# Delta rule as a wavefront over four batches, grams by 32-row tiles, transposes kept from the diagonal-block stage

## The reference, cut to what the change touches

A decoder layer on 32 sequences of 128 tokens by 128 features. The part at issue is the chunked delta rule: 4 heads of width 32, 4 chunks of 32 tokens.

## Time and profile before

| what | us |
|---|---|
| time before, median of 3 (1744.81 to 1747.6) | 1745.74 |
| the profiled execution's own time | 1740.73 |
| its span | 1738.8 |
| diagonal blocks, first to last copy of blocks | 132.8 to 212.0 |
| filters and inverses, TensorE or VectorE busy | about 214 to 357 |
| delta rule, first clearing of its buffers to last copy out | 357.9 to 557.6 |
| delta rule, first rest product to last copy out | 371.4 to 557.6 |
| granted TensorE clock, 180 to 200 / 240 to 320 / 400 to 540 | 0.83 / 0.50 / 0.91 to 1.00 |
| TensorE busy, each 20 us from 380 to 540 | 19.5 to 19.6 |

### The profile page before, as it was taken

How to read it: one execution, slowest core, us unless ns; L and a number is a source line. 1 busy time by engine, 2 the same in 40 slices (tenths; PEclk the granted TensorE clock), 3 DMA queues, 4 the chain that set the end, 5 groups by cost and what they waited for, 6 DMA issues and landing times. The chain is left out here.

```text
span 1738.8 us, 28438 instructions
## 1 busy us (share of the span) xinstructions
PE 1378.6 (79%) x8772; PEld 919.8 (53%) x8772; DVE 1083.7 (62%) x1747; ACT 730.9 (42%) x2236; POOL 441.9 (25%) x469
## 2 busy tenths in 40 slices
PE   4976669989997069304788888778888877999999
PEld 3645569967776058303455555423333324566667
DVE  4434389323334911574577777659999972777776
ACT  1345411112223134211588888556666632422321
POOL 1222222233231000312000000038888880000000
PEclk9998755579999579657699999879999996999999
DMA  2001154500000000003000000000000003000000
GB/s 85 0 0 24 31 163 125 189 10 11 10 12 7 0 3 0 0 2 98 6 0 0 0 0 0 25 0 0 1 0 1 0 0 110 1 7 12 6 6 18
DMA packets 59309, 41.94 MB, mean 24 GB/s; under 512 B 36801, under 2 KB 54337, under 8 KB 58689
## 3 DMA queue, kind: packets, MB, share of 16 engines
q0 software_dynamic: 4608, 16.78, 3.2%
q1 hardware_dynamic: 15266, 16.75, 3.0%
q10 hardware_dynamic: 39392, 7.88, 2.2%
HBM read 35.10 MB, written 6.29 MB: 24 GB/s over the span
## 5 line engine op out<-in xcount | busy, mean ns | idle before, releaser
L1308 ACT ACTIVATE exp_scores<-p_score,neg_score_max 128x128 f32<-128x128 f32 x512 | 182.2, 385 | 28.2 <-DVE neg_score_max L1371 28.2
L1549 PE MATMUL p_slots_in<-logits,x_slots_in 128*128 128x512 f32 x256 | 134.1, 615 | 29.7 <-ACT x_slots_in L1614 22.5
L1793 PEld LDWEIGHTS p_y<-slots_out,exp_t 128*128 128x128 f32 x1024 | 130.8, 192 | 38.3 <-issue 30.9
L1825 ACT ACTIVATE exp_t<-p_comb 128x512 f32<-128x512 f32 x128 | 76.4, 597 | 162.7 <-PE p_comb L1784 162.7
L1541 PE MATMUL p_logit<-phi_t,x_slots_in_t 128*128 128x512 f32 x256 | 135.2, 617 | 1.0 <-ACT x_slots_in_t L1585 0.5
L1782 PE MATMUL p_comb<-x_t,phi_t 128*128 (+1 forms) x256 | 132.6, 600 | 1.7 <-POOL slot_sel L1772 1.7
L1499 POOL TENSOR_TENSOR logits<-logits,slot_max 128x2048 f32<-128x2048 f32 x32 | 116.5, 3641 | 63.6 <-DVE neg_expert_max L1638 39.9
L1793 PE MATMUL p_y<-slots_out,exp_t 128*128 128x128 f32 x1024 | 131.2, 275 | 0.0
L474 PE MATMUL p_fir<-v_flipped,toeplitz 128*128 128x32 f32 x512 | 110.9, 401 | 14.5 <-DMA toeplitz<-in_fir_taps 14.5
L474 PEld LDWEIGHTS p_fir<-v_flipped,toeplitz 128*128 128x128 f32 x512 | 109.9, 332 | 19.5 <-DMA toeplitz<-in_fir_taps 15.9
L1638 DVE TENSOR_REDUCE neg_expert_max<-logits 128x32 f32<-128x2048 f32 x32 | 119.2, 3724 | 0.0
(11 more groups left out here) (260 smaller groups left out, 2802.6 us busy)
## 6 DMA issues: line engine op xcount, KB each, us to landing
toeplitz<-in_fir_taps POOLq DMA_DIRECT2D x32, 512.0 KB, 5.6
expert_w<-in_expert_w SPq DMA_DIRECT2D x1, 4096.0 KB
x_res<-in_x SPq DMA_DIRECT2D x4, 512.0 KB, 11.4
scratch_blocks<-diag_blocks ACTq DMA_DIRECT2D x32, 64.0 KB, 1.8
low<-scratch_blocks SPq DMA_DIRECT2D x1, 2048.0 KB, 8.9
scratch_inv<-inv SPq DMA_DIRECT2D x1, 2048.0 KB, 10.4
inv_blocks<-scratch_inv ACTq DMA_DIRECT2D x64, 32.0 KB, 1.8
mask<-in_mask SPq DMA_DIRECT2D x4, 512.0 KB, 7.0
```

Source lines behind the costliest of these rows:

```text
L1308: ins = act.activation(e[:, u, h, :], p_s[k][:, j * S:(j + 1) * S], ACT.Exp, bias=nmx[:, u, h:h + 1], accum_out=sm[:, u, h:h + 1])
L1549: mm = pe.matmul(p_x[q][:, :], xs[:, (v - USE) % 2, :], lg[:, (v - USE) % NL, 512 * q:512 * q + 512], start=False, stop=True, skip_group_c ...
L1793: mm = pe.matmul(p_y[u][:, j * D:(j + 1) * D], ec[:, u, k, j * S:(j + 1) * S], g.yt[:, k, :], start=k == 0 and j == 0, stop=k == ET - 1, s ...
```

```diff
+def rows(n):
+    return slice(n * CH, (n + 1) * CH)
 def diagonal_blocks(nc, io, g):
@@ -349,70 +314,110 @@
             batch(b, b % 2)
     with Memory(nc) as m:
-        qk = Qk(m, "_a")
+        kq = m.sb("qk_scaled", [128, 2, 2 * D])
+        kqt = m.sb("kt_qt_a", [128, 2, 2 * S])
         blocks = m.sb("diag_blocks", [128, 2, NH, CH])
-        p_g = [m.ps(f"p_gram{u}") for u in range(2)]
-        taken, sent = m.sem("blocks_taken"), [m.sem("blocks_sent0"), m.sem("blocks_sent1")]
+        p_t = [m.ps(f"p_qkt{u}") for u in range(2)]
+        p_g = m.ps("p_gram_a", (128, NH, 512))
+        kq_done, t_done, kqt_done, gram_done, taken = (
+            m.sem(n) for n in ("kq_done", "qkt_done", "kqt_done", "gram_done", "blocks_taken"))
+        kept = [m.sem("qk_kept0"), m.sem("qk_kept1")]
+        taken_act = m.sem("blocks_taken_act")
+        sent = [m.sem("blocks_sent0"), m.sem("blocks_sent1")]
         with nc.Block() as block:
             @block.gpsimd
             def _(pool):
-                qk.credits_pool(pool)
+                pool.sem_inc(kq_done, CREDIT)
+                def scale(b, u):
+                    pool.wait_ge(t_done, free(b))
+                    pool.tensor_tensor(kq[:, u, :].rearrange("p (h d) -> p h d", d=DH),
+                                       at(g.qkv, b)[:, 0:2 * D].rearrange("p (h d) -> p h d", d=DH),
+                                       bc(at(g.norm, b).unsqueeze(2), [128, 2 * NH, DH]), ALU.mult).then_inc(kq_done, 1)
                 with pool.Fori(0, B // 2) as i:
                     for u in range(2):
-                        qk.scale(pool, g, 2 * i + u, u)
+                        scale(2 * i + u, u)
             @block.tensor
             def _(pe):
-                pe.sem_inc(qk.t_done, CREDIT)
-                pe.sem_inc(qk.gram_done, CREDIT)
+                pe.sem_inc(t_done, CREDIT)
+                pe.sem_inc(gram_done, CREDIT)
+                def transpose(b, u):
+                    pe.wait_ge(kq_done, ready(b))
+                    pe.wait_ge(kqt_done, free(b))
+                    pe.transpose(p_t[u][:, 0:S], kq[:, u, D:2 * D], g.ident)
+                    pe.transpose(p_t[u][:, S:2 * S], kq[:, u, 0:D], g.ident).then_inc(t_done, 1)
                 def batch(b, u):
                     if there(b + 1):
-                        qk.transpose(pe, g, b + 1, 1 - u)
-                    pe.wait_ge(qk.km_done, ready(b))
-                    pe.wait_ge(qk.kqt_done, ready(b))
-                    pe.wait_ge(taken, free(b))
+                        transpose(b + 1, 1 - u)
+                    pe.wait_ge(kqt_done, ready(b))
+                    pe.wait_ge(taken, b + 1)
+                    pe.wait_ge(taken_act, b + 1)
                     for h in range(NH):
-                        mm = pe.matmul(p_g[u][:, h * S:(h + 1) * S], qk.km[:, u, h, :], qk.kqt[:, u, 0:S],
-                                       start=True, stop=True)
-                    mm.then_inc(qk.gram_done, 1)
-                qk.transpose(pe, g, 0, 0)
+                        mm = pe.matmul(p_g[:, h, 0:S], kqt[rows(h), u, 0:S], kqt[rows(h), u, 0:S],
+                                       start=True, stop=True, skip_group_check=True)
+                    mm.then_inc(gram_done, 1)
+                transpose(0, 0)
                 batches(pe, batch)
             @block.scalar
             def _(act):
-                act.sem_inc(qk.km_done, CREDIT)
-                act.sem_inc(qk.kqt_done, CREDIT)
-                for u in range(2):
-                    act.sem_inc(sent[u], 16)
+                act.sem_inc(kqt_done, CREDIT)
+                act.sem_inc(taken_act, 1)
+                def take(b, u):
+                    act.wait_ge(t_done, ready(b))
+                    act.wait_ge(gram_done, free(b))
+                    act.wait_ge(kept[u], 8 * (b - u) + 16)
+                    act.activation(kqt[:, u, :], p_t[u][:, 0:2 * S], ACT.Copy).then_inc(kqt_done, 1)
                 def batch(b, u):
                     if there(b + 1):
-                        qk.take(act, g, b + 1, 1 - u)
-                    act.wait_ge(taken, ready(b))
-                    act.dma_start(io.blocks[bass.ds(b, 1)].squeeze(0).rearrange("h p j -> p h j"),
-                                  blocks[:, u, :, :]).then_inc(sent[u], 16)
-                qk.take(act, g, 0, 0)
+                        take(b + 1, 1 - u)
+                    act.wait_ge(gram_done, ready(b))
+                    act.wait_ge(sent[u], 8 * (b - u) + 16)
+                    for n in range(NCH // 2, NCH):
+                        ins = act.activation(blocks[rows(n), u, :, :], p_g[rows(n), :, n * CH:(n + 1) * CH], ACT.Copy)
+                    ins.then_inc(taken_act, 1)
+                take(0, 0)
                 batches(act, batch)
-                for u in range(2):
-                    act.wait_ge(sent[u], 16 * (B // 2 + 1))
             @block.vector
             def _(dve):
-                dve.sem_inc(taken, CREDIT)
+                dve.sem_inc(taken, 1)
                 with dve.Fori(0, B // 2) as i:
                     for u in range(2):
                         b = 2 * i + u
-                        dve.wait_ge(qk.gram_done, ready(b))
+                        dve.wait_ge(gram_done, ready(b))
                         dve.wait_ge(sent[u], 16 * (i + 1))
-                        gram = p_g[u][:, :].rearrange("p (h t) -> p h t", h=NH)
-                        for n in range(NCH):
-                            r = slice(n * CH, (n + 1) * CH)
-                            ins = dve.tensor_copy(blocks[r, u, :, :], gram[r, :, r])
+                        for n in range(NCH // 2):
+                            ins = dve.tensor_copy(blocks[rows(n), u, :, :], p_g[rows(n), :, n * CH:(n + 1) * CH])
                         ins.then_inc(taken, 1)
+            @block.sync
+            def _(sp):
+                for u in range(2):
+                    sp.sem_inc(sent[u], 16)
+                    sp.sem_inc(kept[u], 16)
+                with sp.Fori(0, B // 2) as i:
+                    for u in range(2):
+                        b = 2 * i + u
+                        sp.wait_ge(kqt_done, ready(b))
+                        sp.dma_start(at(g.qkv, b)[:, 0:2 * D], kqt[:, u, :]).then_inc(kept[u], 16)
+                        sp.wait_ge(taken, b + 2)
+                        sp.wait_ge(taken_act, b + 2)
+                        sp.dma_start(io.blocks[bass.ds(b, 1)].squeeze(0).rearrange("h p j -> p h j"),
+                                     blocks[:, u, :, :]).then_inc(sent[u], 16)
+                for u in range(2):
+                    sp.wait_ge(sent[u], 16 * (B // 2 + 1))
+                    sp.wait_ge(kept[u], 16 * (B // 2 + 1))
...
+    R = NCH
+    LAST = B + NCH - 2
+    def there(b):
+        return not isinstance(b, int) or 0 <= b < B
+    def steps(engine, step):
+        for s in range(R):
+            step(s, s, 0)
+        with engine.Fori(1, B // R - 1) as i:
+            for v in range(R):
+                step(R * i + v, v, i)
+        for s in range(B - R, B + R):
+            step(s, s % R, s // R)
     with Memory(nc) as m:
+        kq = m.sb("kt_qt_b", [128, 2, 2 * S])
+        xinv = m.sb("inv_blocks", [128, R, NH, S])
+        ntp = m.sb("masked_grams", [128, R, NH, 2 * S])
+        y = m.sb("y_solved", [128, R, NH, DH])
+        z = m.sb("z_rest", [128, NH, DH])
+        p_g = m.ps("p_grams", (128, NH, 512))
+        p_r, p_y, p_o = m.ps("p_rest"), m.ps("p_solved"), m.ps("p_out")
+        kq_in = [m.sem("kq_in0"), m.sem("kq_in1")]
+        vp_done, gram_done, ntp_done, out_done, taken = (
+            m.sem(n) for n in ("vp_done", "gram_done", "ntp_done", "out_done", "delta_taken"))
+        r_mm, z_done, y_mm, y_done, zeros, vzeros = (
+            m.sem(n) for n in ("r_mm", "z_done", "y_mm", "y_done", "zeros", "v_zeros"))
+        rest_zero = m.sem("rest_zero")
+        inv_in = [m.sem(f"inv_in{v}") for v in range(R)]
+        skew = g.skew
+        def after(engine, sem, n):
+            if not isinstance(n, int) or n > 0:
+                engine.wait_ge(sem, n)
         with nc.Block() as block:
+            @block.sync
+            def _(sp):
+                sp.wait_ge(zeros, 2)
+                def keys(b, u):
+                    after(sp, gram_done, b - 1)
+                    sp.dma_start(kq[:, u, :], at(g.qkv, b)[:, 0:2 * D]).then_inc(kq_in[u], 16)
+                def step(s, v, i):
+                    if there(s + 2) and (not isinstance(s, int) or s + 2 < B):
+                        keys(s + 2, v % 2)
+                    after(sp, y_mm, s - R + 1)
+                    for n in range(NCH):
+                        if there(s - n):
+                            sp.dma_start(xinv[rows(n), v, :, n * CH:(n + 1) * CH],
+                                         io.inv[bass.ds(s - n, 1), :, rows(n), :].squeeze(0).rearrange("h p i -> p h i"))\
+                              .then_inc(inv_in[v], 16)
+                keys(0, 0)
+                keys(1, 1)
```

(235 more changed lines are left out.)

## The result

The changed kernel takes 1777.65 us (median of 4 runs, 1772.2 to 1780.26) beside 1745.28 for the kernel before: a ratio of 1.0182, 95% interval 1.0154 to 1.0211. It is slower by 32 us.

| stage | before | after | difference |
|---|---|---|---|
| diagonal blocks, first to last copy of blocks | 132.8 to 212.0 | 129.9 to 193.6 | 79.2 to 63.7, -15.5 us |
| delta rule, first clearing to last copy out | 357.9 to 557.6 | 342.4 to 596.1 | 199.7 to 253.7, +54 us |
| granted clock, diagonal blocks, 140 to 180 us | 0.91 | 0.50 | |
| granted clock, delta rule, 380 to 540 us; after, 380 to 560 us | 0.97 | 0.50 | |

What follows compares the result with a forecast made beforehand. It took one gram bank set and the store's landing to bound the diagonal blocks (18 us less) and SyncE's load ring the delta rule (6 more): near 12 saved, less 2 for clock, giving 1736 us, range 1703 to 1774.

Steps and rivals of the forecast that it cites:

- The ring: Delta rule: SyncE issues inverse loads after the next key load, which waits for grams; solve waits for them; 5.9 us per step.
- its sum: Delta-rule step: 3.6 us for issues and landing, solve 1.0, grams 1.2, handovers 0.1, together 5.9 us.
- 3.6 to the solve: Delta-rule loads: five SyncE issues at about 0.45 us, the last landing 1.8 us later, given as 3.6 us.
- a somewhat lower clock: Allowance on the whole kernel's forecast: 2 us taken off the net saving of near 12 us.
- the adverse case: Delta rule: TensorE idles each step, clock falls to 0.5, solve and grams stretch over 1 us; about 1770 us, no separate chance.
- The grams' own saving: Delta-rule grams: 32-row tiles overlap, about 1.2 us per step, where full ones take 1.13 per two.
- 18 us less: Diagonal blocks: 2.5 us per batch falls to about 1.9, 0.55 x 32, some 18 us saved.
- The landing: Diagonal blocks: the store that keeps the transposes lands in about 2 us and, with one gram bank set, sets the pace.
- 0.9 for the 12: Delta-rule step: the term called rest, put at 0.9 us of TensorE's work.

## Why the prediction was wrong

**The outcome has one main cause, a ring through a DMA queue, and a second that made the forecast miss.** The wavefront's loads of the inverses stand behind a key load in SyncE's queue, and that key load waits for the grams formed at the end of the step before. So each solve waited for transfers issued only after those grams: 4.05 us from key load to solve in a step of 7.30. With the inverse loads put ahead of the key load, nothing else changed and the clock still at 0.50, the kernel took 1718.4 us instead of 1777.7, a ratio of 0.983 (0.980 to 0.985) to the kernel before. The order of one queue is worth 59 us and turns slower into faster.

**The ring was foreseen, and its sum was right at the higher clock, in part by luck.** The prediction put the step at 5.9 us: 3.6 to the solve, 1.0 solve, 1.2 grams, 0.1 handovers. With two idle matmuls put into the wait of each step the kernel took 1769.8 us, and where the clock was up its steps took 5.83 to 6.02. Two errors cancel: key load to solve took 3.94 us instead of 3.6 (the key load's own issue is 0.5, the gap to the next 0.2, four loads 1.95), and solve and grams together 1.9 instead of 2.2, because four 32-row grams overlap to 0.71 us. The 3.6 was short by its own terms: five issues at 0.45 and a landing of 1.8 behind them are 4.05, and 3.6 comes out only if the landing is counted from the start of the fifth issue.

**The step that failed is the clock.** The prediction took TensorE's times at 2.4 GHz, took off 2 us for "a somewhat lower clock", and named 0.5 only as the adverse case at 1770 us. The granted clock was 0.50, 1.2 GHz, all through the stage, where it had been 0.97. Solve and grams became 3.25 us instead of 1.9, and the step 7.30 instead of 5.9: 1.4 us in each of 31 steps are 43 us. That is most of the 47 by which the delta rule's stage missed (253.7 us against 207) and about the 42 by which the kernel did (1777.7 less 1736). The term was mis-sized by a factor of twenty, and it turned a small gain into a loss. No run had the changed kernel at the higher clock throughout, so the 43 us are worked out from steps at either clock.

**The reason given for the adverse case was also off.** It was that TensorE would idle in every step, "as in the filter stage". But in the filter stage of the kernel before TensorE was busy 80.0 of 80 us, with 128x128 weights and 32 columns, and the clock was 0.50. In the wavefront with the loads ahead it was busy 139.4 of 140 us and the clock stayed at 0.50. In the diagonal blocks, grams over 128 rows instead of 32, with 13.4 us busy in 20 instead of 13.8, had a clock of 1.00 instead of 0.50. So there the 32-row tiles lowered it. In the delta rule grams over full rows gave 0.64 with the wait and 0.80 without, in one execution each, so both seem to count there. The outputs and the solve have the filters' shape and are 3.8 us of TensorE's work in a step; whether they would hold the clock down by themselves was not run. How much of the fall is due to the gone transposes and products of the old form stays open as well; no run put them back into the wavefront.

The Trainium skill, "TensorE: Matmul & The Clock Gate", section "What's actually happening", has the clock gate set by how busy TensorE has been. The busy share of the profile does not follow that here: it was 69 to 100% in the stretches at 0.50 named above and 67% in the one at 1.00, so that share does not tell which clock will be granted.

**The grams' own saving was real.** Four grams in 32-row tiles took 1.24 us at the lower clock, and 3.76 over all rows: a factor of 3.0. At the higher clock it was 0.71 against 1.97, a factor of 2.8. The same page of the Trainium skill, section "Measured speedup vs the span model", gives a measured 3.07 for four row tiles of 512 columns, with which this trace agrees at the lower clock, for 256. The saving lay on the ring and was paid back there in clock.

**The diagonal blocks came out nearly as forecast, with one reading behind them off.** 18 us less were predicted, from 2.5 to 1.9 us per batch with the store's landing in the loop; 15.5 were measured, 63.7 us for 32 batches, with ScalarE idle 31.2 us for the store. With the store left out and the old delta rule kept, the stage took 49.9 us and the kernel 1712.7, a ratio of 0.980 (0.977 to 0.984). The landing was 2.0 us, as assumed. The prediction had ScalarE's copies fill nearly all of the old 2.5 us per batch. But the head copies were busy 36.4 us and the copies of the transposes 12.3 over the 32 batches, which is 1.5 us per batch, as four head copies overlap to 1.14 us. The Trainium skill, "DMA: Bandwidth & Descriptors", section "Anatomy of one DMA — SWDGE (gpsimd) path", puts the fixed part of a transfer issued by GpSimd at about 2.0 us. These transfers went through SyncE's queue, 2.0 us for a store of 128 KB and 1.7 for an inverse block of 16 KB, so the trace is near that figure and, for the small ones, below it.

**What did the wavefront itself bring?** With its ring open it takes 5.30 us per batch at the lower clock against 5.8 for the old form at 0.97. It is less work, and yet the best kernel of this study by the median, 1712.7 us against 1718.4, is the one that keeps the old delta rule. The intervals of the two ratios overlap, so which of them is faster is not shown. The diagonal blocks alone gave back 29 us of their stage, and the store that the wavefront needs takes 14 us of it.

## What to carry to other kernels

When a queue issues loads of two kinds, write down for each what the one ahead of it waits for: an in-order queue passes that wait on, and a prefetch placed behind a late one is no prefetch. When a change makes TensorE's instructions smaller or packs them into tiles of the array, price the critical products at both clock levels before summing: here the clock of the old form, 0.97, said nothing of the new one's, 0.50. Look also at what TensorE did wherever the profile shows the lower clock; here a stage at 0.50 with TensorE busy throughout stood in the profile before. A step that is near the edge should be given as two cases with a chance each, not as one with a small allowance.

## What the runs showed of the hardware

- 12 products of 128x32 weights and 32 columns, issued so that neighbours go to different column groups, took 0.45 us at the higher clock and 0.65 at the lower; before, 8 such products in one column group took 0.69 at the higher clock. The prediction had 0.9 for the 12.
- 32-row tiles of four heads are cheap in time (0.71 us for four grams of 256 columns at the higher clock, 1.24 at the lower) and came with a granted clock of 0.50 in a stage where the full-row form had 1.00.
- One kernel, with its loads ahead and one idle matmul per step, had executions of 1716 us with a mean granted clock of 0.829 and of about 1772 us with 0.793; which stages made the difference is not shown.
- Products of 128x128 weights with 32 columns kept TensorE busy 80.0 of 80 us in the filter stage of the kernel before, at a granted clock of 0.50.
